# A sixth column of embeddings fetched by rows, with two roundings of x moved from ScalarE to VectorE

### Which function is being tuned?

```python
lin = bias + x_num @ w_num + lin_cat[fid, x_cat].sum(axis=1)
vn = x_num[:, :, None] * v_num[None, :, :]
vc = v_cat[fid, x_cat]                       # 1024 samples x 26 fields x 64
v = jnp.concatenate([vn, vc], axis=1)
sum_v = v.sum(axis=1)
interactions = 0.5 * (sum_v * sum_v - (v * v).sum(axis=1)).sum(axis=1, keepdims=True)
deep_in = jnp.concatenate([x_num, vc.reshape(vc.shape[0], -1)], axis=1)
h = jax.nn.relu(deep_in @ W1 + b1)           # 1677 -> 1024
h = jax.nn.relu(h @ W2 + b2)                 # -> 512
h = jax.nn.relu(h @ W3 + b3)                 # -> 256
return lin + interactions + h @ Wo + bo
```

### What was edited?

`ALONE` has six columns, field 25 in each of the tiles 2 to 7 (before: field 25 of the tiles 2, 3, 5 and 6, and field 24 of tile 6), so GpSimd has one gather fewer. SyncE fetches 604 of the 768 rows (`BY_SP`, per column), ScalarE the other 164, 41 in each of the tiles 2 to 5: 24 behind part 0 and 17 behind part 4. In these tiles VectorE rounds the parts 1 and 4 itself. In the tiles 6 and 7 the order of the last fields and parts changes. In tile 7 the column is brought home behind x's part 5.

```diff
@@ -30,7 +30,7 @@
 
 
 FINE = range(TILES - 2, TILES)
-FINE_BLOCKS = BLOCKS[:GROUPS - 2] + [[KB - 1]] + [[k] for k in BLOCKS[GROUPS - 2]]
+FINE_BLOCKS = BLOCKS[:GROUPS - 2] + [[KB - 3], [KB - 1], [KB - 2]]
 SPLIT_GROUP = GROUPS - 2
 EARLY = 10
 SUM_FIRST = 7
@@ -57,9 +57,9 @@
 PIECE = 256
 SEEN_IN_PSUM = SPLIT_BEFORE[GROUPS - 1]
 GATHERED = 16
-ALONE = [(2, FIELDS - 1), (3, FIELDS - 1), (5, FIELDS - 1), (6, FIELDS - 2), (6, FIELDS - 1)]
+ALONE = [(t, FIELDS - 1) for t in range(2, TILES)]
 EARLY_ALONE = 2
-BY_SP = len(ALONE) - 1
+BY_SP = [P, P, 96, 80, 80, 92]
 ROW_BYTES = 4 * ROW
 ALONE_OF = {t: [c for c, (u, _) in enumerate(ALONE) if u == t] for t in sorted({u for u, _ in ALONE})}
 RUN = 32
@@ -67,12 +67,13 @@
 ALONE_FIELDS = sorted({f for _, f in ALONE})
 GATHERED_FIELDS = FIELDS - len(ALONE_FIELDS)
 SPLIT_FIELD = 4 * SPLIT_GROUP
-FINE_ORDER = [*range(SPLIT_FIELD), *range(FIELDS - 2, FIELDS), *range(SPLIT_FIELD, FIELDS - 2)]
-BATCH_ROWS = RUN
+FINE_ORDER = [*range(SPLIT_FIELD + 2), *range(FIELDS - 2, FIELDS), *range(SPLIT_FIELD + 2, FIELDS - 2)]
 BATCHES_TO_VECTORS = 2
 BATCHES_TO_NUMBERS = 4
 BATCHES_BEFORE = {4: 2, 5: 5, 6: 7, 7: 10}
-ACT_ROWS = {0: 12, 1: 10, 4: 10}
+ACT_ROWS = {0: 24, 4: 17}
+X_BY_VECTOR = (1, 4)
+ACT_TILES = range(2, TILES - 2)
 
 
 def deepfm(nc, table, x_cat, x_cat_alone, x_num_rows, x_num, v_num, w_num, W1, W2, W3, vectors, out):
@@ -224,6 +225,9 @@
         def group_no(t, g):
             return t * GROUPS + fine_before(t) + g
 
+        def x_uses(t, g):
+            return t * (GROUPS - 1) + fine_before(t) + g + 1
+
         def blocks(t):
             return FINE_BLOCKS if isinstance(t, int) and t in FINE else BLOCKS
 
@@ -252,16 +256,15 @@
 
         table_bytes = table.bitcast(U8).rearrange("n e -> (n e)")
 
-        def load_alone(engine, kind, n0, n1):
-
-            c, b = divmod(n0, P)
-            q, i = divmod(b, RUN)
+        def load_alone(engine, kind, c, b0, b1):
+
+            q, i = divmod(b0, RUN)
             found = nc.values_load_multi_w_load_instructions(
-                rows_alone[q:q + 1, c * RUN + i:c * RUN + i + n1 - n0], engines=[kind], min_val=0,
+                rows_alone[q:q + 1, c * RUN + i:c * RUN + i + b1 - b0], engines=[kind], min_val=0,
                 max_val=(len(ALONE_FIELDS) * VOCAB - 1) * ROW_BYTES,
                 skip_runtime_bounds_check_because="VectorE clamps the row numbers")[1]
-            for j, at in enumerate(found):
-                engine.dma_start(emb_alone(c, c + 1)[b + j:b + j + 1, :].bitcast(U8),
+            for b, at in enumerate(found, b0):
+                engine.dma_start(emb_alone(c, c + 1)[b:b + 1, :].bitcast(U8),
                                  table_bytes[bass.ds(at, ROW_BYTES)].unsqueeze(0)).then_inc(alone_loaded[c], 16)
 
         block = ctx.enter_context(nc.Block())
@@ -280,28 +283,25 @@
                 sp.dma_start(*chunk_source(j)).then_inc(chunk_loaded[chunk_slot(j)], 16)
             load_xnum(1, 1)
             sp.wait_ge(rows_alone_ready, 1)
+            runs = [(c, b, min(b + RUN, n)) for c, n in enumerate(BY_SP) for b in range(0, n, RUN)]
...
@@ -348,8 +348,8 @@
                     if t in ALONE_OF:
                         pe.wait_ge(alone_home, list(ALONE_OF).index(t) + 1)
                     pe.wait_ge(gathered[p][GROUPS - 1], lands_last(t))
-                elif t in FINE and g > SPLIT_GROUP:
-                    pe.wait_ge(gathered_pair[t][g - SPLIT_GROUP - 1], 2 * GATHERED)
+                elif t in FINE and g >= SPLIT_GROUP:
+                    pe.wait_ge(gathered_pair[t][blocks(t)[g][0] - 2 * SPLIT_GROUP], 2 * GATHERED)
                 else:
                     pe.wait_ge(gathered[p][g], 2 * len(BLOCKS[g]) * GATHERED * use)
                 for n, k in enumerate(blocks(t)[g]):
@@ -625,9 +625,6 @@
                         act.wait_ge(acc_done[1], t)
                 act.activation(x_hi[s][:, 0:n], xT[s][:, 0:n], ACT.Copy).then_inc(x_hi_ready, 1)
 
-            def x_uses(t, g):
-                return t * (GROUPS - 1) + fine_before(t) + g + 1
-
             def take_h1(t, p):
                 act.wait_ge(acc_done[0], t + 1)
                 act.activation(h1[:, 0:BANK], acc[p][0][:, :], ACT.Copy).then_inc(h1_taken[0], 1)
@@ -642,13 +639,21 @@
                 act.activation(sq_out.rearrange("b (k e) -> b k e", e=P), pairs(p, 0, KB)[:, :, 1:1 + P],
                                ACT.Square, accum_out=emb_sq[:, :]).then_inc(sq_done, 1)
 
+            away = [(c, b) for c, n in enumerate(BY_SP) for b in range(n, P)]
+
             def fetch(t, g):
 
-                n = (t - 2) * RUN + sum(ACT_ROWS[a] for a in ACT_ROWS if a < g)
-                if n < P:
-                    if n == 0:
-                        act.wait_ge(rows_alone_ready, 1)
-                    load_alone(act, mybir.EngineType.Activation, BY_SP * P + n, BY_SP * P + n + ACT_ROWS[g])
+                if t not in ACT_TILES or g not in ACT_ROWS:
+                    return
+                n0 = (t - ACT_TILES[0]) * sum(ACT_ROWS.values()) + sum(ACT_ROWS[a] for a in ACT_ROWS if a < g)
+                n1 = min(n0 + ACT_ROWS[g], len(away))
+                if n0 == 0:
+                    act.wait_ge(rows_alone_ready, 1)
+                while n0 < n1:
+                    c, b = away[n0]
+                    n = min(RUN - b % RUN, n1 - n0)
+                    load_alone(act, mybir.EngineType.Activation, c, b, b + n)
+                    n0 += n
 
             def bring_home(t, p):
 
@@ -672,12 +677,10 @@
                 h_part(3 * t - 1, xT[slot(t, p, 1)][:, :], hT_hi[1][:, :])
                 split_chunks(0)
                 x_part(t, p, 0)
-                if not first:
-                    fetch(t, 0)
+                fetch(t, 0)
                 split_chunks(1)
-                x_part(t, p, 1)
-                if not first:
-                    fetch(t, 1)
+                if t not in ACT_TILES:
+                    x_part(t, p, 1)
                 split_chunks(2)
                 x_part(t, p, 2)
                 h_part(3 * t, hT[:, :], hT_hi[0][:, :])
@@ -688,12 +691,15 @@
                 else:
                     act.wait_ge(squares_ready, t - 1)
                 squares(1 - p)
-                x_part(t, p, 4)
-                if t in ALONE_OF:
+                if t not in ACT_TILES:
+                    x_part(t, p, 4)
+                if t in ALONE_OF and t < TILES - 1:
                     bring_home(t, p)
-                if not first:
-                    fetch(t, 4)
-                for g in range(5, len(blocks(t))):
+                fetch(t, 4)
+                x_part(t, p, 5)
+                if t == TILES - 1:
+                    bring_home(t, p)
+                for g in range(6, len(blocks(t))):
                     x_part(t, p, g)
 
             act.wait_ge(wnum_loaded, 16)
@@ -815,8 +821,15 @@
 
                 dve.tensor_copy(rows[p][:, :], cat[:, bass.ds(t * FIELDS, FIELDS)]).then_inc(rows_ready, 1)
 
-            def x_part(t, p, g):
+            def x_part(t, p, g, rounds=False):
                 s, n = slot(t, p, g), len(blocks(t)[g]) * P
+                if rounds:
+                    dve.wait_ge(x_turned, group_no(t, g) + 1)
+                    if g >= 2:
+                        dve.wait_ge(x_used, x_uses(t, g - 2))
+                    else:
+                        dve.wait_ge(acc_done[1], t)
+                    dve.tensor_copy(x_hi[s][:, 0:n], xT[s][:, 0:n]).then_inc(x_hi_ready, 1)
                 dve.wait_ge(x_hi_ready, group_no(t, g) + 1)
                 dve.tensor_tensor(x_lo[s][:, 0:n], xT[s][:, 0:n], x_hi[s][:, 0:n].bitcast(F32),
                                   ALU.subtract).then_inc(x_lo_ready, 1)
@@ -883,7 +896,7 @@
                 dve.scalar_tensor_tensor(out=y[:, bass.ds(t, 1)], in0=score[:, 3:4], scalar=total[:, K:ROW],
                                          in1=score[:, 1:2], op0=ALU.add, op1=ALU.add).then_inc(y_ready, 1)
 
-            def tile(t, p, use=None, first=False, last=False):
+            def tile(t, p, use=None, first=False, last=False, rounds=()):
 
                 def split_chunks(n):
                     if first:
@@ -896,7 +909,7 @@
                 split_chunks(0)
                 x_part(t, p, 0)
                 split_chunks(1)
-                x_part(t, p, 1)
+                x_part(t, p, 1, 1 in rounds)
                 split_chunks(2)
                 if first:
                     dve.wait_ge(vectors_loaded, 16)
@@ -909,7 +922,7 @@
                 sum_pairs(1 - p, SUM_FIRST, KB, pair_rest)
                 add_pairs(3 * t - 1)
                 sum_halves(3 * t)
-                x_part(t, p, 4)
+                x_part(t, p, 4, 4 in rounds)
                 if first:
                     square_numbers()
                 if last:
@@ -949,7 +962,7 @@
                 for p in range(2):
                     t = 2 * i + 2 + p
                     take_rows(t + 1, 1 - p)
-                    tile(t, p, i + 2 + p)
```

(22 more changed lines are left out.)

### Where does the old version spend its time?

One profiled execution on the slowest core, in us unless ns is written; L12 is line 12 of the kernel. 1 busy time (PEld: TensorE's weight loads), 2 busy tenths in 40 slices (PEclk: granted clock), 3 DMA queues, 4 the chain that ended last, 5 costly groups with the idle time before them and its releaser, 6 DMA issues. The chain is left out here.

```text
span 276.2 us, 4628 instructions
## 1 busy us (share of the span) xinstructions
PE 243.0 (88%) x1168; PEld 192.3 (70%) x1168; DVE 124.4 (45%) x299; ACT 87.9 (32%) x163; POOL 193.4 (70%) x211
## 2 busy tenths in 40 slices
PE   0097759999999988999799989999799999999895
PEld 0054437788788866888488867887588887888684
DVE  2866644737741704245241714245142544255553
ACT  3799964523120402213030402213030222213151
POOL 4777777777777777777777777777777777777300
PEclk9999995999999999999999999999899999999999
DMA  6888896444234332334234332433333322332300
GB/s 186 258 264 278 263 280 174 27 53 85 33 25 35 30 31 26 29 27 39 28 27 33 35 28 27 32 27 35 30 28 30 29 24 27 29 26 27 22 0 2
DMA packets 13027, 18.56 MB, mean 67 GB/s; under 512 B 5301, under 2 KB 6713, under 8 KB 13001
## 3 DMA queue, kind: packets, MB, share of 16 engines
q0 software_dynamic: 6496, 6.77, 28.6%
q10 hardware_dynamic: 3312, 7.90, 8.4%
q1 hardware_dynamic: 3192, 3.60, 4.5%
HBM read 18.25 MB, written 0.00 MB: 66 GB/s over the span
## 5 line engine op out<-in xcount | busy, mean ns | idle before, releaser
L329 POOL DMA_INDIRECT emb<-in_table,rows x203 | 192.6, 949 | 64.3 <-issue 61.6
L374 PE MATMUL acc<-w_hi,x_hi 128*128 128x512 f32 x208 | 90.5, 435 | 4.1 <-ACT x_hi L626 4.1
L374 PE MATMUL acc<-w_lo,x_hi 128*128 128x512 f32 x208 | 84.9, 408 | 0.0
L382 PE MATMUL acc<-w_hi,x_lo 128*128 128x512 f32 x208 | 68.2, 405 | 0.0
L626 ACT ACTIVATE x_hi<-xT 128x256 fp32r<-128x256 f32 (+1 forms) x58 | 20.8, 359 | 140.7 <-PE xT L356 118.0
L821 DVE TENSOR_TENSOR x_lo<-xT,x_hi 128x256 fp32r<-128x256 f32 (+1 forms) x58 | 22.8, 394 | 91.1 <-ACT x_hi L626 90.9
L374 PEld LDWEIGHTS acc<-w_hi,x_hi 128*128 128x128 f32 x208 | 40.6, 195 | 15.8 <-ACT x_hi L626 8.0
L382 PEld LDWEIGHTS acc<-w_hi,x_lo 128*128 128x128 f32 x208 | 40.3, 195 | 10.1
L374 PEld LDWEIGHTS acc<-w_lo,x_hi 128*128 128x128 f32 x208 | 40.9, 197 | 6.3
L356 PE MATMUL xT<-ident,emb 128*128 128x128 f32 x104 | 22.2, 286 | 25.6 <-DMA emb<-in_table,rows 25.6
L356 PEld LDWEIGHTS xT<-ident,emb 128*128 128x128 f32 x104 | 13.6, 144 | 35.5 <-DMA emb<-in_table,rows 18.1
(11 more groups left out here) (105 smaller groups left out, 220.8 us busy)
## 6 DMA issues: line engine op xcount, KB each, us to landing
raw<-in_W ACTq DMA_DIRECT2D x15, 512.0 KB, 5.0
emb_early<-in_table SPq DMA_DIRECT2D x256, 0.3 KB
raw<-in_table SPq DMA_DIRECT2D x256, 0.3 KB
emb<-in_table,rows POOLq DMA_INDIRECT x203, 3.3
raw<-in_table ACTq DMA_DIRECT2D x128, 0.3 KB
raw<-in_W SPq DMA_DIRECT2D x3, 512.0 KB, 6.6
emb<-in_w_num SPq DMA_DIRECT2D x1, 504.8 KB, 4.2
raw<-in_v_num SPq DMA_DIRECT2D x1, 416.0 KB
```

Source lines behind the costliest of these rows:

```text
L329: pool.indirect_dma_start(emb[p][:, f * ROW:(f + 1) * ROW], None, table, bass.IndirectOffsetOnAxis(ap=rows[p][:, f:f + 1], axis=0),).then_ ...
L374: pe.matmul(acc[p][h][:, :], x_hi[slot(t, p, g)][:, n * P:(n + 1) * P], w[:, k, h * BANK:(h + 1) * BANK], start=False, stop=False)
L382: mm = pe.matmul(acc[p][h][:, :], x_lo[slot(t, p, g)][:, n * P:(n + 1) * P], w1_hi[:, k, h * BANK:(h + 1) * BANK], start=False, stop=ends ...
```

### What were the times without the change?

| | |
|---|---|
| time, median of 3 runs (lowest to highest) | 278.28 us (277.98 to 278.35) |
| the profiled execution | 278.02 us, span 276.2 us |
| PE busy | 243.0 us (88%) |
| POOL busy | 193.4 us (70%), and 61.6 us of "issue" between its gathers |
| DVE busy | 124.4 us (45%) |
| ACT busy | 87.9 us (32%), the issuing of DMAs not counted |
| mean granted TensorE clock | 0.981 |

### Faster or slower?

The edit hardly moved the run time (-0.44%).

The change takes the kernel from 278.31 us (277.95 to 278.95, 15 runs) to 276.96 us (276.51 to 277.95, 15 runs). The ratio is 0.9956 with a 95% interval of 0.9948 to 0.9965, which is 1.2 us, and 1.0 to 1.4 us by the interval (the medians lie 1.35 us apart; a ratio on record is not exactly the quotient of the two medians). The forecast was 277.7 us, a gain of 0.6. Of all the executions in this document only two were slow, at a lower granted clock: 310.95 and 311.79 us, both of the kernel with the sixth column and the old shares.

What follows compares the result with a forecast made beforehand. The prediction took GpSimd's gather stream to pace the kernel: one gather less gives 1.25 us, of which ScalarE's late sixth part takes back about half, so 278.28 - 0.6 = 277.7 us, range 276.6 to 279.2.

Steps and rivals of the forecast that it cites:

- That GpSimd paces the kernel and a gather is worth 1.25 us of its stream: GpSimd's stream: 203 gathers start between 4.4 and 257.7 us, one every 1.25 us; one fewer ends it 1.25 us earlier.
- That the stream gives the whole 1.25 us at the end: Last turn of x: up to 1.25 us earlier, 0.74 us being idle there, if TensorE comes earlier through tile 5.
- That ScalarE's longer fetch takes back about half: ScalarE's fetch ahead of x's sixth part: 17 rows instead of 10, late rounding takes back about half of 1.25 us.
- The estimate for tile 3: ScalarE's rounding behind the fetch: copy at 128.0, plus 2.3 and 5.8 for 17 rows, 136.1 us against 135.76 before.
- That a slow stretch of TensorE in tile 5 might go and give 0.8 us: Tile 5, behind a 1.87 us gather wait: products took 0.63 us against some 0.4; a shorter wait may save 0.8 us.
- The strongest way to the other side, delays that repeat over four tiles: Tiles 2 to 5: ScalarE's delay repeats, 0.4 to 0.6 us each, about 2 us, time 278.9 us; slower by over 0.2%: 0.27.
- That the tail of 15 us behind the last turn is not touched: Kernel's end: the span ends 15 us behind the landing at 261.16 us, and the change leaves that tail alone.
- The size: Whole kernel: a gain of 0.6 us, from 278.28 to 277.7 us; chance of faster by over 0.2%: 0.47.

### Why was the prediction right, and where it was wrong?

The main cause of the measured gain of 1.2 us (1.0 to 1.4) is the one gather that GpSimd no longer issues in tile 7. With that gather alone left out of the kernel before it took 277.10 us against 278.05, a ratio of 0.9964 (0.9951 to 0.9976), or 1.0 us. The whole change has 0.9956. The rest comes with the new shares of ScalarE and VectorE, which with the old 203 gathers gave 0.9987 (0.9977 to 0.9996), or 0.4 us. The new order of the last fields and parts was not run by itself; from the turn of tile 7's part 4 to its last turn TensorE took 6.8 us with either order once the gather was gone.

*That GpSimd paces the kernel and a gather is worth 1.25 us of its stream:* right. 203 gathers ran from 4.4 to 257.7 us, one every 1.25.

*That the stream gives the whole 1.25 us at the end:* this failed. The change has 25 gathers in each of the tiles 2 to 6 where the kernel before had 25, 25, 26, 25 and 24. Both sums are 125, so tile 7 starts no earlier, and its fields 16 to 19 land when they did before. TensorE turns them at 253.47 us before and then needs 6.8 us of products up to the last turn. Before, it stood 0.74 us on the way for the last field. With that gather left out of the kernel before it ran through, and the last turn came at 260.33 us instead of 261.16: a gain of 0.83 us and not 1.25. A gather taken away in tile 4, ahead of all of this, moved that turn by the full amount, to 259.86. This rests on one trace of each; by the times, ratios of 0.9964 and 0.9954 with intervals that overlap, the two can't be told apart. The forecast saw that only 0.74 us of idle time stood before the last turn, and expected TensorE to win the rest by coming earlier through tile 5. It did not look at the landing of field 19, five gathers ahead of the last one, for which TensorE has to wait however early it comes, and which paces the end next.

*That ScalarE's longer fetch takes back about half:* this is the term that was mis-sized. The forecast put it at some 0.6 us, from an estimate of 0.4 for one stretch, and it measured nothing. Without it the forecast would have been 277.0 us, as measured, but by luck: the gather gave 0.8 us and not 1.25, and the new shares gave 0.4 that the forecast did not have. TensorE did wait for ScalarE, 1.66 us in tile 4 for part 2, then 1.08, 1.00 and 1.26 us, but with ScalarE's fetch left out the ratio was 0.9959 (0.9946 to 0.9972), the same as the change's, where a further 0.6 us would have made it 0.993. TensorE's waits for ScalarE turned back into waits for gathers, 2.15 us in tile 5 and 0.39 in tile 7, and part 4 of tile 7 was turned at 253.48 all the same. The reason is again that a landing paces the end: between tile 5 and the fields of tile 7 TensorE has slack (in the changed kernel it stands 0.68 us at 248.94), and a delay smaller than the slack is absorbed. The estimate for tile 3, a rounding at 136.1 us where it came at 135.76 before, was near the 135.41 measured, but its terms were off both ways. The copy home went at 126.70 and not 128.0, since it waits for no sum of that moment, the fetch followed it by 1.8 us and not 2.3, and its 17 rows took 6.8 us and not 5.8, with two loads of row numbers. The extra cost sat in the other stretch, which the forecast had not summed: 24 rows took 8.1 us with one load, 9.9 with two and 11.2 with three. The forecast saw a second load only where a stretch crosses into another column; it also comes at every 32nd row of one column.

*That a slow stretch of TensorE in tile 5 might go and give 0.8 us:* in the traces it went and gave nothing. PE's timeline had products of 0.63 us there before and of 0.40 after. The granted clock shows the same in the windows (stretch in us, busy time of the engines, PEclk, DMA share, GB/s), first before, then after:

```profile
194.00:204.00 10.00, 8.13 (x31) 6.00 (x30) 2.34 (x13) 0.81 (x3) 7.55 (x9) 0.83 0.30 30
```

```profile
194.00:204.00 10.00, 8.74 (x40) 6.73 (x39) 3.23 (x15) 1.26 (x3) 7.56 (x8) 1.00 0.32 29
```

Before, the granted clock was 0.50 between 198.5 and 201.4 us, the lower of the two levels, 1.2 GHz, with products starting 0.43 us apart; after, it was 1.00, 2.4 GHz, and they start 0.23 us apart. It fell behind a wait of 1.87 us. But the length of the wait does not decide it by itself: with that gather of tile 7 left out of the kernel before, the clock fell behind a wait of 1.83 us in tile 4 and not behind one of 1.84 in tile 5, and with ScalarE's fetch left out of the change it fell behind 2.15 us in tile 5 and not behind 1.99, 1.88 and 1.87 earlier in the same execution. What the dip costs is absorbed like ScalarE's delay: part 4 of tile 7 was turned at 253.48 us behind a dip in tile 5 and at 253.51 with none there. The Trainium skill (TensorE: Matmul & The Clock Gate, Wait — 56ns, not 53.3ns?) gives 426.7 ns between starts at 1.2 GHz for 512 columns and 215.7 ns at 2.4 GHz; the trace agrees at the lower level, and its 0.23 us is a little above the page's figure at the upper one.

*The strongest way to the other side, delays that repeat over four tiles:* it did not come true, because the second half of the change prevents it. (Its own terms, 2 us of delay less the 1.25, give 279.0 us and not 278.9.) The sixth column with the old shares, ScalarE rounding every part and fetching in three stretches, took 308.52 us. There TensorE waited 31.0 us for ScalarE, and the late sums held up GpSimd for 26.6 us. The new shares, two roundings on VectorE and two stretches of fetching instead of three, are what makes the column affordable: the change is 31.6 us faster than that kernel, although without the column they are worth only 0.4. Which of the two does it was not run apart.

*That the tail of 15 us behind the last turn is not touched:* this failed by a little. It took 276.2 - 261.16 = 15.0 us in the trace before, 275.5 - 260.77 = 14.7 in the change and 275.9 - 261.23 = 14.7 with the new shares alone.

*The size:* 0.6 us was forecast and 1.2 measured, twice as much. The direction and the range (276.6 to 279.2) held.

What stays open is why the new shares give 0.4 us. In the trace of the kernel with the new shares and the old 203 gathers the last turn is no earlier than before (261.23, and 261.16) and the store of y is issued at 274.04, against 273.99. The store itself lands in 1.5 us instead of 1.8, and this is where the tail is shorter. In the traces it took 1.8 to 1.9 us in the kernel before and the two that only leave out a gather of it, 1.7 in the kernel with the sixth column and the old shares, and 1.4 to 1.5 in the four kernels in which VectorE rounds two parts of x. One profiled execution of each is little, no run isolated it, and nothing in the traces says why, as the store and its bytes are the same.

### What carries over to other kernels?

Where one engine feeds another in a stream, ask which landing paces the end once the last wait is gone: in these traces taking a gather out ahead of that landing moved the end by the whole of it (1.3 us), and taking one out behind it by little more than the idle time that the last wait showed (0.8 us). A delay of an engine beside the stream cost nothing here while it was smaller than the slack before the next landing that must be waited for (ScalarE held TensorE up by 1.0 to 1.7 us at a time, where without that TensorE waits 1.9 to 2.2 us a tile for gathers), and far more than itself once it grew in every tile (2.2 to 4.4 us a wait) and came back to the engine that feeds. So judge the two halves of such a change together: here the new shares are worth 0.4 us alone, and without them the column costs 30 us.

### What did the runs show of the hardware that was not expected?

- A fetch of 24 rows by plain DMAs took ScalarE 8.1 us (0.34 us a row) with its row numbers loaded in one piece, 9.9 us with two loads and 11.2 us with three; a single load took 0.60 to 3.87 us, 1.6 in the median.
- TensorE's granted clock fell to 0.50 behind a wait of 1.87 us in one execution and behind 1.83 us in another, and stayed at 1.00 behind waits of 1.84 and 1.99 us.
- The same store of 4 KB at the kernel's end landed in 1.4 to 1.9 us in eight traces: 1.4 or 1.5 in the four kernels in which VectorE rounds two parts of x and 1.7 to 1.9 in the four others.
